# A decoder layer on one core: the causal mask added on the tensor engine instead of the vector engine

## The chip, the core and the metric

The kernel runs on one core of one Trainium2 chip. The time is that of the device, in microseconds (us), from one launch of the whole program. Five engines work side by side, each through its own queue in order: the tensor engine (PE; its weight loads, PEld, are listed apart), the vector engine (DVE), the scalar engine (ACT), GpSimd (POOL) and the sync engine (SP), which here issues the DMA transfers. They wait for one another through semaphores.

## The reference

```python
x = x + attention(layernorm(x), wq, wk, wv, wo)        # 16 heads of 128, causal, rotary
x = x + cross_attention(layernorm(x), ctx, ctx, gamma) # 8 heads of 32 over the hidden axis
x = x + experts(layernorm(x), router_w, router_b, expert_w, expert_b)
```

x is 16 sequences of 256 tokens by 512, float32. Only the first line is touched by the change:

```python
attn = einsum('bhqd,bhkd->bhqk', q, k) * scale
attn = where((k_pos > q_pos - 256) & (k_pos <= q_pos), attn, finfo.min)
attn = softmax(attn, axis=-1)
```

With 256 tokens the window of 256 never cuts anything, so the mask is the causal one.

## The kernel before

The program has three stages: self-attention (to about 1885 us), cross-attention (to about 2440 us), and the expert mix. The self-attention stage works in units. A unit is one group of four heads (of four groups) for one pair of sequences (of eight), so there are 32 units. A unit has 16 slots. In nearly every slot the tensor engine does one projection: 12 matmuls of 128x128 by 128x512 that accumulate in one bank of PSUM (q and k at L536 or L539 by which operand is loaded, v the same, the output projection at L560). Float32 is split into a rounded high part and a rest, so that three products (whi, wlo and the rest of x) give one exact enough product.

The attention proper is laid between the projections. A score step is one head of one sequence; there are 32 x 8 = 256 of them, one in every second slot. The 256 queries of a sequence stand in two tiles of 128. A score step computes only the blocks that the mask leaves: queries 0 to 127 against keys 0 to 127 (L570, columns 0 to 127 of a PSUM bank SC), and queries 128 to 255 against keys 0 to 255 (L571, columns 128 to 383). Two banks SC take turns. In both query tiles one block is on the diagonal and needs the triangular mask: columns 0 to 127 and columns 256 to 383.

Then in turn: the vector engine adds the mask (0 on and below the diagonal, -3e38 above it, a bf16 tile of 128x128) to both diagonal blocks in place in PSUM (L866), waits for its own add, and takes the negated maximum of each query tile (L871). The scalar engine computes the exponentials from PSUM with the sums (L705). The vector engine multiplies by the inverse sum (L876, L880). The tensor engine transposes the three blocks (L579), the scalar engine copies them out (L712), and the tensor engine multiplies them with v (L590, L591). The scalar engine rounds the result (L718) and the vector engine takes the rest (L885) for the output projection.

Beside that the vector engine multiplies q and k by the rotary tables (L845 to L847), and GpSimd adds the two products (L433), which gives qt and kt. It also adds the residual (L855) and, in the first seven units, normalises the next pair of sequences (L894 to L926), which the tensor engine transposes (L549).

The order on each engine is fixed by the slot number s: every engine runs through the same slots and does what the tables say for each. The tensor engine does scores(s // 2) in even slots ahead of the slot's projection, prob_transposes and weigh in odd slots ahead of it. GpSimd makes the constants (L412 to L425) after its first eight rests of weights. The tensor engine waits once, ahead of slot 0, until s_const says that all of them are made.

Of the kernel before, what the change touches and what calls it, by code (L numbers as in the profile page):

```python
# [13 lines left out]
P = 128  # L14
# [21 lines left out]
def attention_stages(nc, x, w_all, rope, xt, x1, ctx_in, ctx_t, gamma, sq, sk, mv2, mv3, x2, x2_at, cst):  # L36


    ident, mask = cst["ident"], cst["mask"]
    ctx = ExitStack()  # L40
    with ctx:
        def sb(name, shape, dt):
# [90 lines left out]
        s_blk = sem("a_blk")  # L133
        s_mul, s_rot = sem("a_mul"), sem("a_rot")
        s_vev = sem("a_vev")
        s_msk = sem("a_msk")
        s_sc, s_nmx, s_exp = sem("a_sc"), sem("a_nmx"), sem("a_exp")
        s_ri, s_pr = sem("a_ri"), sem("a_pr")
        s_pt, s_pte, s_pv = sem("a_pt"), sem("a_pte"), sem("a_pv")
# [270 lines left out]
        @block.gpsimd  # L410
        def _(pool):
            nc.gpsimd.memset(ident[:, :], 0.0).then_inc(s_const, 1)  # L412
            pool.wait_ge(s_const, 1)
            nc.gpsimd.affine_select(out=ident[:, :], in_=ident[:, :], compare_op=ALU.not_equal, fill=1.0, base=0,
                                    pattern=[[-1, P]], channel_multiplier=1).then_inc(s_const, 1)

            def constants():
                pool.wait_ge(s_const, 2)
                nc.gpsimd.memset(mask[:, :], 0.0).then_inc(s_const, 1)
                nc.gpsimd.memset(cst["ones"][:, :], 1.0).then_inc(s_const, 1)  # L420
                nc.gpsimd.memset(cst["tri"][:, :], 1.0).then_inc(s_const, 1)
                pool.wait_ge(s_const, 5)
                nc.gpsimd.affine_select(out=mask[:, :], in_=mask[:, :], compare_op=ALU.is_ge, fill=MASKED,
                                        base=0, pattern=[[-1, P]], channel_multiplier=1).then_inc(s_const, 1)
                nc.gpsimd.affine_select(out=cst["tri"][:, :], in_=cst["tri"][:, :], compare_op=ALU.is_ge, fill=0.0,  # L425
                                        base=0, pattern=[[1, P]], channel_multiplier=-1).then_inc(s_const, 1)

            def turn_add(kind, u, h):
                r = place[kind, u, h]
                pool.wait_ge(s_mul, r + 1)  # L430
                if u:
                    pool.wait_ge(s_sc, 8 * (u - 1) + 2 * h + 2)
                nc.gpsimd.tensor_tensor(qk["QK".index(kind)][h][:, :, :].rearrange("p b n -> p (b n)"), rot[r % 2][:, :],  # L433
                                        swp[r % 2][:, :], ALU.add).then_inc(s_rot, 1)

            def w_rest(g, kind, c):
                i = sequence(g, kind, c)
                pool.wait_ge(s_whi, i + 1)
                n = chunk_of(g, kind, c)
                nc.gpsimd.tensor_tensor(wlo[:, n, :], raw[:, i % 4, :], whi[:, n, :].bitcast(F32),  # L440
                                        ALU.subtract).then_inc(s_wlo, 1)

            def q_rest(m):
                pool.wait_ge(c_qhi, m + 1)
                nc.gpsimd.tensor_tensor(qp[m % 2][:, 1, :], xnq[:, :], qp[m % 2][:, 0, :].bitcast(F32),
                                        ALU.subtract).then_inc(c_qlo, 1)

            def k_rest(m):
                pool.wait_ge(c_khi, m + 1)
                nc.gpsimd.tensor_tensor(kp[m % 2][:, 1, :], cin[:, m % 3, :], kp[m % 2][:, 0, :].bitcast(F32),  # L450
                                        ALU.subtract).then_inc(c_klo, 1)

            def pair_sum(n, k):
                s = CB * n + 2 * k
                a, b = xprt[s % RING], xprt[(s + 1) % RING]
                pool.wait_ge(c_pv, s + 1)
                for h in range(XPT):
                    pool.wait_ge(c_exp, 4 * (s + 1) + h + 1)
                    nc.gpsimd.tensor_tensor(a[:, h, :], a[:, h, :], b[:, h, :], ALU.add).then_inc(c_add, 1)  # L459

            def x_residual(n):
                pool.wait_ge(c_on, n + 1)
                nc.gpsimd.tensor_tensor(x2[:, n, :], onm[:, :], x2[:, n, :], ALU.add).then_inc(c_x2, 1)

            def row_of_ones(i):
                nc.gpsimd.memset(kst[i][KS:KM, :, :].bitcast(F32), 1.0).then_inc(c_ones, 1)
                pool.wait_ge(c_ones, i + 2)

            for part in FIRST_WEIGHTS[:8]:
                w_rest(*part)  # L470
            constants()
            for s in range(-3, LAST + 1):
                if s - 1 in at and at[s - 1][0] in "QK":
                    turn_add(*at[s - 1])
                if s < 1:
                    w_rest(*FIRST_WEIGHTS[11 + s])
                for part in converted(s):
                    w_rest(*part)
                if s in (TAIL - 1, TAIL + 2, TAIL + 5):
                    q_rest((s - TAIL + 1) // 3)  # L480
                    k_rest((s - TAIL + 1) // 3)
                if s == TAIL + 8:
                    q_rest(3)
                    nc.gpsimd.memset(xones[:, :], 1.0).then_inc(c_ones, 1)
                    pool.wait_ge(c_ones, 1)
                    pool.wait_ge(s_blk, number["V", LASTU, 3] + 1)
                    row_of_ones(0)
                if s == TAIL + 11:
                    pool.wait_ge(s_rot, 2 * HG * UNITS)
                    pool.wait_ge(s_blk, number["K", LASTU, 3] + 1)  # L490
                    row_of_ones(1)
                    row_of_ones(2)
            for n in range(TILES + 2):
                if tile(n - 1):
                    pair_sum(n - 1, 1)
                if tile(n + 3):
                    k_rest(n + 3)
                if tile(n):
                    pair_sum(n, 0)
                if tile(n - 2):  # L500
                    x_residual(n - 2)
                if tile(n + 4):
                    q_rest(n + 4)

        @block.tensor
        def _(pe):
# [57 lines left out]
            def scores(a):  # L564
                u, h, b = a // 8, a % 8 // 2, a % 2
                pe.wait_ge(s_rot, place["K", u, h] + 1)
                if a >= 2:
                    pe.wait_ge(s_exp, 2 * a - 2)
                bank, qT, kT = SC[a % 2], qk[0][h][:, b, :], qk[1][h][:, b, :]
                nc.tensor.matmul(bank[:, 0:P], qT[:, 0:P], kT[:, 0:P], start=True, stop=True)  # L570
                nc.tensor.matmul(bank[:, P:3 * P], qT[:, P:2 * P], kT[:, 0:2 * P], start=True,  # L571
                                 stop=True).then_inc(s_sc, 1)

            def prob_transposes(a):
# [74 lines left out]
            pe.wait_ge(s_const, 2)  # L649
            for s in range(FIRST, LAST):  # L650
                if s == 0:
                    pe.wait_ge(s_const, 7)
                if s % 2 == 0 and 0 <= s // 2 < STEPS:
                    scores(s // 2)
                if s % 2 and 0 <= (s - 3) // 2 < STEPS:
                    prob_transposes((s - 3) // 2)
                if s % 2 and 0 <= (s - 5) // 2 < STEPS:
                    weigh((s - 5) // 2)
                if s in at:
                    kind, u, i = at[s]  # L660
                    if kind == "O":
                        out_projection(u, i)
                    else:
                        projection(kind, u, i)
                if s in turned:
                    turn(*turned[s][1:])
                if s == TAIL + MAX_AT:
                    max_transposes(0)
                for k in range(*SCORES_AT.get(s - TAIL, (0, 0))):
                    x_scores(k // 4, k % 4)  # L670
# [158 lines left out]
        def _(dve):  # L829
# [32 lines left out]

            def maxima(a):
                dve.wait_ge(s_sc, a + 1)
                diagonal = SC[a % 2][:, :].rearrange("p (t n) -> p t n", t=TB)[:, :, 0:P]
                nc.vector.tensor_tensor(diagonal, diagonal, mask[:, :].unsqueeze(1).broadcast_to([P, TB, P]),  # L866
                                        ALU.add).then_inc(s_msk, 1)
                dve.wait_ge(s_msk, a + 1)
                for t in range(TB):
                    lo, hi = (0, P) if t == 0 else (P, 3 * P)  # L870
                    nc.vector.tensor_reduce(nmx[:, a % 4, t:t + 1], SC[a % 2][:, lo:hi], AX.X, ALU.max,  # L871
                                            negate=True).then_inc(s_nmx, 1)
# [567 lines left out]
def decoder_layer(nc, x, ctx_in, ctx_t, w_all, gamma, router_w, router_b, expert_w, expert_b, rope, out):  # L1440
# [5 lines left out]
    with ctx:  # L1446
        def sb(name, shape, dt):
            return ctx.enter_context(nc.sbuf_tensor(name, shape, dt))

        cst = dict(ident=sb("ident", [P, P], F32), mask=sb("mask", [P, P], BF16),  # L1450
                   ones=sb("ones", [P, P], BF16), tri=sb("tri", [P, P], BF16))
        mv2 = sb("mv2", [P, TILES, 2], F32)
        mv3 = sb("mv3", [P, TILES, 2], F32)
# [43 lines left out]
```

## Time and profile before

| | |
|---|---|
| median of 3 runs | 2631.93 us (2631.4 to 2636.49) |
| the profiled execution | 2631.4 us, span 2629.7 us |
| tensor engine (PE) busy | 2512.0 us, 96% |
| weight loads (PEld) busy | 1885.8 us, 72% |
| vector engine (DVE) busy | 1875.7 us, 71% |
| scalar engine (ACT) busy | 958.9 us, 36% |
| GpSimd (POOL) busy | 861.5 us, 33% |
| granted clock of the tensor engine, mean | 0.98 |

A matmul record runs from its start to a modelled end, and matmuls overlap, so the pace is read from the distance between starts. A float32 matmul leaves two records and two loads. A row of the timeline merges records of one kind that follow each other: x2 are two of them, and the number before it is their common duration. What stands in brackets is how long the engine was idle ahead of the row, and which instruction ended that. Names are written without buffer numbers: sc is the bank of the scores, pj that of a projection, pr the probabilities.

### The profile page before, as it was taken

What the parts mean: (1) busy time and instruction counts of PE and PEld (TensorE: products, weight loads), DVE (VectorE), ACT (ScalarE), POOL (GpSimd) and SP (SyncE); (2) the same over time, 40 slices, a digit from 0 to 9 for tenths busy, and PEclk for the clock granted to TensorE, in tenths of its full rate; (3) what the DMA queues carried; (4) which work ended last, traced back from release to release, by engine and by line L of the source; (5) the groups of instructions that cost most, each with busy time, mean ns of one, the idle gap of its engine ahead of it and who ended that gap; (6) DMA issues with size and microseconds to landing.
All of it is one profiled execution on the core that took longest, in us unless ns stands there. A gap on an engine that the chain in (4) does not pass through costs nothing. (4 is left out here: it accounts for less than half of the span.)

```text
span 2629.7 us, 36626 instructions
## 1 busy us (share of the span) xinstructions
PE 2512.0 (96%) x12424; PEld 1885.8 (72%) x12424; DVE 1875.7 (71%) x3978; ACT 958.9 (36%) x2434; POOL 861.5 (33%) x696
## 2 busy tenths in 40 slices
PE   6999999999999999999999999999889999998894
PEld 5788888888888888888888888888634444442673
DVE  5887887666667666666766677777768878885657
ACT  2323223322222232222233222223257777776220
POOL 3211112321111232111123211122258888887000
PEclk8999999999999999999999999999989999999897
DMA  3222233221222222122222212222356676661003
GB/s 120 65 81 94 102 120 125 90 81 65 84 100 73 86 91 81 65 91 96 71 88 89 81 64 81 99 78 89 117 177 218 221 226 221 215 213 60 21 1 128
DMA packets 170150, 280.56 MB, mean 107 GB/s; under 512 B 15088, under 2 KB 81648, under 8 KB 169968
## 3 DMA queue, kind: packets, MB, share of 16 engines
q1 hardware_dynamic: 169968, 278.23, 31.4%
q8 instruction: 103, 1.69, 0.3%
q14 instruction: 79, 0.65, 0.1%
HBM read 185.37 MB, written 92.27 MB: 106 GB/s over the span
## 5 line engine op out<-in xcount | busy, mean ns | idle before, releaser
L539 PE MATMUL pj<-xnt,whi 128*128 128x512 f32 x2048 | 718.9, 412 | 7.3 <-DVE xnt L926 7.3
L705 ACT ACTIVATE pr<-sc,nmx 128x128 f32<-128x128 f32 (+1 forms) x512 | 210.6, 416 | 1011.2 <-DVE nmx L871 1008.1
L433 POOL TENSOR_TENSOR qt<-rot,swp 128x512 f32<-128x512 f32 x128 | 165.8, 1296 | 1038.0 <-DVE swp L847 1035.3
L539 PEld LDWEIGHTS pj<-xnt,whi 128*128 128x128 f32 x2048 | 388.1, 189 | 87.7 <-DVE xnt L926 8.1
L539 PE MATMUL pj<-xnt,wlo 128*128 128x512 f32 x1024 | 400.7, 391 | 0.0
L536 PE MATMUL pj<-whi,xnt 128*128 128x512 f32 x1024 | 358.5, 411 | 4.1 <-issue 4.1
L459 POOL TENSOR_TENSOR xprt<-xprt,xprt 128x512 f32<-128x512 f32 x256 | 320.6, 1284 | 83.6 <-PE ob L626 83.6
L762 ACT ACTIVATE xprt<-pj 128x512 f32<-128x512 f32 x512 | 290.8, 595 | 145.5 <-PE pj L615 143.9
L845 DVE TENSOR_TENSOR rot<-pj,trig 128x512 f32<-128x512 f32 x256 | 176.4, 689 | 137.2 <-PE pj L539 136.4
L955 DVE TENSOR_REDUCE xnmx<-sc 128x1 f32<-128x512 f32 x342 | 227.2, 680 | 65.0 <-PE sc L604 64.7
L433 POOL TENSOR_TENSOR kt<-rot,swp 128x512 f32<-128x512 f32 x128 | 164.8, 1287 | 304.4 <-DVE swp L847 304.4
L880 DVE TENSOR_SCALAR pr<-pr,rinv 128x128 f32<-128x128 f32 (+1 forms) x512 | 250.7, 531 | 9.0
L615 PE MATMUL pj<-qst,kst 98*128 98x512 f32 x512 | 213.1, 418 | 13.9 <-DMA qst<-xmlo 10.2
L536 PEld LDWEIGHTS pj<-whi,xnt 128*128 128x128 f32 x1024 | 193.2, 189 | 44.1 <-issue 4.5
L539 PEld LDWEIGHTS pj<-xnt,wlo 128*128 128x128 f32 x1024 | 194.9, 190 | 37.0
L560 PE MATMUL pj<-whi,ohi 128*128 128x512 f32 x512 | 218.9, 428 | 0.0
L560 PE MATMUL pj<-whi,olo 128*128 128x512 f32 x512 | 201.8, 394 | 0.0
L560 PE MATMUL pj<-wlo,ohi 128*128 128x512 f32 x512 | 199.7, 390 | 0.0
L536 PE MATMUL pj<-wlo,xnt 128*128 128x512 f32 x512 | 199.6, 390 | 0.0
L866 DVE TENSOR_TENSOR sc<-sc,mask 128x256 f32<-128x256 f32 x256 | 107.7, 421 | 109.5 <-PE sc L571 109.5
L855 DVE TENSOR_TENSOR xio<-pj,xio 128x512 f32<-128x512 f32 x128 | 88.3, 690 | 136.4 <-PE pj L560 136.4
L846 DVE TENSOR_TENSOR swp<-pj,trig 64x512 f32<-64x512 f32 x256 | 177.3, 692 | 3.4
(180 smaller groups left out, 4272.5 us busy)
## 6 DMA issues: line engine op xcount, KB each, us to landing
xnt<-xt_scratch SPq DMA_DIRECT2D x48, 1024.0 KB, 7.1
x_scratch<-xio SPq DMA_DIRECT2D x64, 512.0 KB, 3.6
xio<-x_scratch SPq DMA_DIRECT2D x48, 512.0 KB, 3.9
qst<-sq_scratch SPq DMA_DIRECT2D x192, 128.0 KB, 2.5
kst<-sk_scratch SPq DMA_DIRECT2D x192, 128.0 KB, 2.6
raw<-in_w_all_dram SPq DMA_DIRECT2D x64, 256.0 KB, 4.8
xt_scratch<-xnt SPq DMA_DIRECT2D x16, 1024.0 KB, 8.4
sq_scratch<-qp SPq DMA_DIRECT2D x32, 512.0 KB, 3.4
```

The source lines that it names most:

```text
L433: nc.gpsimd.tensor_tensor(qk["QK".index(kind)][h][:, :, :].rearrange("p b n -> p (b n)"), rot[r % 2][:, :], swp[r % 2][:, :], ALU.add).the ...
L459: nc.gpsimd.tensor_tensor(a[:, h, :], a[:, h, :], b[:, h, :], ALU.add).then_inc(c_add, 1)
L536: last = nc.tensor.matmul(bank[:, :], moving[:, i * P:(i + 1) * P], wpart[:, w, :], start=(k == 0), stop=(k == 3 * CB - 1))
L539: last = nc.tensor.matmul(bank[:, :], wpart[:, w, i * HD:(i + 1) * HD], moving, start=(k == 0), stop=(k == 3 * CB - 1))
L560: last = nc.tensor.matmul(PJ[n % 3][:, :], o[:, h, tok], w[:, CH_O + h, :], start=(h == 0 and k == 0), stop=(h == HG - 1 and k == 2))
L615: nc.tensor.matmul(XST[h % 2][:, :], kst[n % STACKS][0:KM, h, c * P:(c + 1) * P], qst[n % STACKS][0:KM, h, :], start=True, stop=True).then ...
L705: nc.scalar.activation(pr[:, a % 4, lo:hi], SC[a % 2][:, lo:hi], ACT.Exp, bias=nmx[:, a % 4, t:t + 1], accum_out=rsum[:, a % 4, t:t + 1]). ...
L762: nc.scalar.activation(xprt[s % RING][:, h, :], XST[h % 2][:, :], ACT.Exp).then_inc(c_exp, 1)
L845: nc.vector.tensor_tensor(ro, bank, table(slice(0, P), q), ALU.mult)
L846: nc.vector.tensor_tensor(sw[top], bank[low], table(low, q + 1), ALU.mult)
L880: nc.vector.tensor_scalar(pr[:, a % 4, lo:hi], pr[:, a % 4, lo:hi], rinv[:, a % 4, t:t + 1], None, ALU.mult).then_inc(s_pr, 1)
L955: nc.vector.tensor_reduce(xnmx[:, m % 2, k:k + 1], XSC[(4 * g + q) % 3][:, :], AX.X, ALU.max, negate=True).then_inc(c_mx, 1)
```

## The change

The mask add on the vector engine and its semaphore s_msk go. In their place the tensor engine accumulates the mask in PSUM: after each scores matmul one more matmul, with a new bf16 identity of 128x128 as the loaded operand and the mask as the streamed one, adds identity^T x mask to the diagonal block. GpSimd makes the identity with one memset and one select more, and s_const now counts to 9.

```diff
             def constants():
                 pool.wait_ge(s_const, 2)
+                nc.gpsimd.memset(identb[:, :], 0.0).then_inc(s_const, 1)
                 nc.gpsimd.memset(mask[:, :], 0.0).then_inc(s_const, 1)
...
-                pool.wait_ge(s_const, 5)
+                pool.wait_ge(s_const, 6)
+                nc.gpsimd.affine_select(out=identb[:, :], in_=identb[:, :], compare_op=ALU.not_equal, fill=1.0, base=0,
+                                        pattern=[[-1, P]], channel_multiplier=1).then_inc(s_const, 1)
...
-                nc.tensor.matmul(bank[:, 0:P], qT[:, 0:P], kT[:, 0:P], start=True, stop=True)
-                nc.tensor.matmul(bank[:, P:3 * P], qT[:, P:2 * P], kT[:, 0:2 * P], start=True,
+                nc.tensor.matmul(bank[:, 0:P], qT[:, 0:P], kT[:, 0:P], start=True, stop=False)
+                nc.tensor.matmul(bank[:, 0:P], identb[:, :], mask[:, :], start=False, stop=True)
+                nc.tensor.matmul(bank[:, P:3 * P], qT[:, P:2 * P], kT[:, 0:2 * P], start=True, stop=False)
+                nc.tensor.matmul(bank[:, 2 * P:3 * P], identb[:, :], mask[:, :], start=False,
                                  stop=True).then_inc(s_sc, 1)
...
                 if s == 0:
-                    pe.wait_ge(s_const, 7)
+                    pe.wait_ge(s_const, 9)
...
             def maxima(a):
                 dve.wait_ge(s_sc, a + 1)
-                diagonal = SC[a % 2][:, :].rearrange("p (t n) -> p t n", t=TB)[:, :, 0:P]
-                nc.vector.tensor_tensor(diagonal, diagonal, mask[:, :].unsqueeze(1).broadcast_to([P, TB, P]),
-                                        ALU.add).then_inc(s_msk, 1)
-                dve.wait_ge(s_msk, a + 1)
```

On the tensor engine, around the second score step of the program, these rows stood in a row before:

```order
L536 MATMUL pj<-whi,xnt_73 128x512
L570 MATMUL sc<-kt_63,qt_59 128x128 [waits a_rot]
L571 MATMUL sc<-kt_63,qt_59 128x256
L536 MATMUL pj<-whi,xnt_73 128x512 [waits a_mul,w_lo,a_llo]
L536 MATMUL pj<-wlo,xnt_73 128x512
```

and these stand there now (the streamed operand is named first, the loaded one second):

```order
L538 MATMUL pj<-whi,xnt_73 128x512
L572 MATMUL sc<-kt_63,qt_59 128x128 [waits a_rot]
L573 MATMUL sc<-mask,identb 128x128
L574 MATMUL sc<-kt_63,qt_59 128x256
L575 MATMUL sc<-mask,identb 128x128
L538 MATMUL pj<-whi,xnt_73 128x512 [waits a_mul,w_lo,a_llo]
L538 MATMUL pj<-wlo,xnt_73 128x512
```

Two matmuls are new, one behind each scores matmul, and nothing else changed its place; a row each is one instruction, and no wait was added. On the vector engine, in the unit in which the statistics of the next sequences (L894, L896) stand between score steps, it was before:

```order
L894 BN_STATS bn<-raw_49 128x6 [waits a_xl]
L896 BN_AGGR mv<-bn 128x2 [waits a_st1]
L866 TENSOR_TENSOR sc<-sc,mask 128x2x128 [waits a_sc]
L871 TENSOR_REDUCE nmx<-sc 128x1 [waits a_msk]
L871 TENSOR_REDUCE nmx<-sc 128x1
L894 BN_STATS bn<-raw_49 128x6 [waits a_xl]
```

and it is now:

```order
L894 BN_STATS bn<-raw_49 128x6 [waits a_xl]
L896 BN_AGGR mv<-bn 128x2 [waits a_st1]
L871 TENSOR_REDUCE nmx<-sc 128x1 [waits a_sc]
L871 TENSOR_REDUCE nmx<-sc 128x1
L894 BN_STATS bn<-raw_49 128x6 [waits a_xl]
```

The add and the wait for it are gone, and the first maximum waits for the scores itself.

## Rows read from the trace of the kernel before

**Rows 1.** The page, part 1: busy time of each engine.

```profile
PE 2512.0 (96%) x12424; PEld 1885.8 (72%) x12424; DVE 1875.7 (71%) x3978; ACT 958.9 (36%) x2434; POOL 861.5 (33%) x696
```

**Rows 2.** Stretches: length; busy us of PE, PEld, DVE, ACT, POOL; clock; DMA share, GB/s.

```profile
60.00:1880.00 1820.00, 1806.84 (x8871) 1513.89 (x8869) 1297.61 (x2786) 523.40 (x1600) 406.17 (x315) 1.00 0.25 88
1880.00:1955.00 75.00, 60.16 (x245) 32.90 (x245) 53.12 (x101) 28.65 (x57) 26.15 (x21) 0.89 0.44 144
...
80.00:84.00 4.00, 3.76 (x9) 2.98 (x10) 1.84 (x5) 2.08 (x7) 0.58 (x1) 0.50 0.66 221
...
2545.00:2590.00 45.00, 42.53 (x212) 33.46 (x211) 31.68 (x138) 7.17 (x12) 0.00 (x0) 1.00 0.00 1
...
2597.00:2600.00 3.00, 1.54 (x12) 0.98 (x10) 0.65 (x1) 0.60 (x1) 0.00 (x0) 0.50 0.00 0
```

**Rows 3.** Timeline of PE in a steady unit: start, duration, instruction.

```profile
609.96 0.38 PE L570 MATMUL sc<-kt,qt 128*128 128x128 f32 x2
610.18 0.60 PE L571 MATMUL sc<-kt,qt 128*128 128x256 f32 x2
...
610.84 0.39 PE L539 MATMUL pj<-xnt,wlo 128*128 128x512 f32 x1
611.07 0.63 PE L539 MATMUL pj<-xnt,whi 128*128 128x512 f32 x2
...
617.11 0.38 PE L570 MATMUL sc<-kt,qt 128*128 128x128 f32 x2
```

**Rows 4.** Timeline of PE: the first scores, and rows with idle time ahead.

```profile
35.81 0.38 PE L570 MATMUL sc<-kt,qt 128*128 128x128 f32 x2
...
66.29 0.49 PE L570 MATMUL sc<-kt,qt 128*128 128x128 f32 x2 [2.04 <-POOL kt L433]
...
78.26 0.49 PE L570 MATMUL sc<-kt,qt 128*128 128x128 f32 x2 [2.05 <-POOL kt L433]
...
80.24 0.79 PE L539 MATMUL pj<-xnt,whi 128*128 128x512 f32 x1 [0.94 <-DVE xnt L926]
...
498.49 0.67 PE L590 MATMUL ob<-prt,v 128*128 128x256 f32 x2 [1.55 <-DVE olo L885]
...
1877.33 0.67 PE L590 MATMUL ob<-prt,v 128*128 128x256 f32 x2 [1.55 <-DVE olo L885]
...
1879.97 0.55 PE L579 MATMUL tr<-ident,pr 128*128 128x128 f32 x3 [1.08 <-DVE pr L880]
```

**Rows 5.** Timeline of PEld (weight loads) in the same steady place.

```profile
610.07 0.30 PEld L571 LDWEIGHTS sc<-kt,qt 128*128 128x128 f32 x2
610.40 0.19 PEld L539 LDWEIGHTS pj<-xnt,whi 128*128 128x128 f32 x1
```

**Rows 6.** Timeline of PE near the end: the program's only bf16 matmuls.

```profile
2598.17 0.31 PE L1267 MATMUL f_rk<-tri,eqt 128*128 128x128 bf16 x1
2598.28 0.42 PE L1267 MATMUL f_rk<-ones,eqt 128*128 128x128 bf16 x2
```

**Rows 7.** Timeline of PEld around a one-column float32 matmul at full clock.

```profile
2551.00 0.30 PEld L1255 LDWEIGHTS f_cn<-count,same 128*128 128x128 f32 x2 [0.17 <-DVE ew L1405]
2551.22 0.19 PEld L1248 LDWEIGHTS f_z<-ewp,fhi 128*128 128x128 f32 x1
```

**Rows 8.** Groups by line: xcount, busy us, mean ns, idle before and its releaser.

```profile
L866 DVE TENSOR_TENSOR sc<-sc,mask 128x256 f32<-128x256 f32 x256 | 107.7, 421 | 109.5 <-PE sc L571 109.5
```

**Rows 9.** Timeline of DVE at the places of rows 4.

```profile
70.00 0.69 DVE L845 TENSOR_TENSOR rot<-pj,trig 128x512 f32<-128x512 f32 x1 [0.32 <-PE pj L539]
...
76.18 0.69 DVE L847 TENSOR_TENSOR swp<-pj,trig 64x512 f32<-64x512 f32 x1
76.79 0.41 DVE L866 TENSOR_TENSOR sc<-sc,mask 128x256 f32<-128x256 f32 x1
...
497.66 0.69 DVE L885 TENSOR_TENSOR olo<-ob,ohi 128x512 fp32r<-128x512 f32 x1 [3.64 <-ACT ohi L718]
...
1877.10 0.42 DVE L866 TENSOR_TENSOR sc<-sc,mask 128x256 f32<-128x256 f32 x1
```

**Rows 10.** Timeline of POOL: the last of the constants.

```profile
23.26 0.29 POOL L425 TENSOR_SCALAR_AFFINE_SELECT tri<-tri 128x128 bf16<-128x128 bf16 x1
```

More of the change, by code:

```diff
@@ L36, in attention_stages @@
 def attention_stages(nc, x, w_all, rope, xt, x1, ctx_in, ctx_t, gamma, sq, sk, mv2, mv3, x2, x2_at, cst):
-    ident, mask = cst["ident"], cst["mask"]
+    ident, identb, mask = cst["ident"], cst["identb"], cst["mask"]
     ctx = ExitStack()
@@ L135, in attention_stages @@
         s_vev = sem("a_vev")
-        s_msk = sem("a_msk")
         s_sc, s_nmx, s_exp = sem("a_sc"), sem("a_nmx"), sem("a_exp")
@@ L1448, in sb @@
             return ctx.enter_context(nc.sbuf_tensor(name, shape, dt))
-        cst = dict(ident=sb("ident", [P, P], F32), mask=sb("mask", [P, P], BF16),
+        cst = dict(ident=sb("ident", [P, P], F32), identb=sb("identb", [P, P], BF16), mask=sb("mask", [P, P], BF16),
                    ones=sb("ones", [P, P], BF16), tri=sb("tri", [P, P], BF16))
```

## The prediction

> **What bounds the kernel now.** I read four views. The page's first part comes first: the tensor engine is busy for 96% of the span, the vector engine for 71% [rows 1]. A busy tensor engine is not yet the bound, since the ends of its matmuls are modelled, so the second view is the table of stretches. From 60 to 1880 us, which is the attention stage with the change in it, the tensor engine is busy 1806.8 of 1820 us and the vector engine 1297.6 [rows 2]. The tensor engine stands still for 13.2 us there; all else is pace. The third view is its timeline in a steady place [rows 3]. A 512-column matmul starts 0.23 us after the one before it (610.84 to 611.07), with no gap. The two passes of the 128-column scores matmul (one float32 matmul leaves two records) take 0.22 us from 609.96 to 610.18, 0.11 each. From 610.18 to 610.84 stand the two 256-column passes and one projection matmul of 0.23, which leaves 0.43, or 0.215 a pass. From one score step to the next it is 7.15 us (609.96 to 617.11). The fourth view is the list of the places where the tensor engine was idle in that stretch. There are nine; rows 4 show six of them. **So whatever lengthens the tensor engine's own work in a score step is paid in full, and what shortens the vector engine's comes back only where one of the nine idle places hangs on it.**
>
> **The change part by part.**
>
> *Added on the tensor engine.* Each of the 256 score steps gets two bf16 matmuls with the identity as the loaded and the mask as the streamed operand, 128 columns each: 512 in all. The trace has no bf16 matmul at full clock, so the price is put together from three things: the identity's load, its own pass, and the load that follows it.
>
> The identity's load lies beside the float32 pass ahead of it. A load starts when the pass before its own starts: those of L571 begin at 610.07, with the second L570 pass, and the projection's at 610.40, with the second L571 pass [rows 5]. These passes last 0.11 and 0.215 us, so the identity's load has room and costs nothing; without that cover it would add what sticks out, which the upper bound holds.
>
> The own pass streams 128 columns. Ten bf16 matmuls of this size ran at a granted clock of 0.50, that is at the lower level of 1.2 GHz [rows 2], 0.11 us apart (2598.17 to 2598.28) [rows 6]. At full clock that is 0.055 us, an estimate from these rows.
>
> The load behind it is a 4-byte one again (q for L571, x or weights for the projection). By rows 5 it starts no earlier than the identity's pass. How long such a load takes is shown at L1255, at a granted clock of 1.00 [rows 2], where the tensor engine has one column to stream: its loads and the next one start at 2551.00 and 2551.22, two in 0.22 us [rows 7]. So the 0.055 us of the identity's pass lie inside a load of 0.11 us, and the pair costs 0.11. **512 x 0.110 = 56.3 us.**
>
> Both ends: no less than the columns, 0.055 each, 28 us; no more than a 512-column matmul with its load [rows 3], 0.23 each, 118 us. I take 0.11, to which the 128-column passes of rows 3 and the loads of rows 7 both point.
>
> *Removed from the vector engine.* 256 adds of 421 ns, 107.7 us, each with a wait behind it. In steady units they are off the path: ahead of 55 of them the vector engine had been idle for 109.5 us in all, waiting for these very matmuls [rows 8]. What comes back is read at the idle places one by one.
>
> At 66.29 and 78.26 the scores wait 2.04 and 2.05 us for k [rows 4]. The chain behind the second: the vector engine waits for a projection until 70.00, then runs without a gap to the last rope product of k at 76.18; the mask add that it did next stands behind that, at 76.79 [rows 9]. No add is in this chain, nor in the first, which has the same shape, so nothing comes back. The wait of 0.94 us at 80.24 does hang on the add at 76.79, and so does the one of 1.08 us at 1879.97 on the add at 1877.10, and one more behind it: at most 0.42 us each, 1.3 us in all. At 498.49, and at two more places like it, the wait is for an o remainder, ahead of which the vector engine itself was idle for 3.64 us [rows 9]; its relief gives nothing there. The wait at 1877.33 ends with an o remainder too, behind residual work in whose row stands no add.
>
> *Given back by the waits.* The 0.22 us of new work per step fall inside waits whose end another engine's chain sets. Seven such places, 1.5 us.
>
> *The clock.* Behind the wait at 80.24 the granted clock was 0.50 for at least 4 us [rows 2]; a shorter wait might save half of that, 2 us. I count nothing, and keep it in the range.
>
> *Set-up.* GpSimd makes the identity with a memset and a select more, about 0.3 us each by the row of the last select [rows 10]. The last select now starts at 23.26, the first scores matmul, the one that waits for all constants, at 35.81 [rows 4]: 12 us of cover. Nothing is paid, and the new tile of 256 bytes per partition moves no other work.
>
> **Sum:** 56.3 - 1.3 - 1.5 = 53.5 us. The profiled execution took 2631.4 us (span 2629.7), 0.5 under the median of 2631.93. 2631.4 + 53.5 = 2684.9: **2685 us**, 2.0% slower.
>
> **Rivals.**
>
> 1. *Only the columns of the pair count.* 512 x 0.055 = 28, less 2.8: 2631.4 + 25.4 = 2657. For it: loads and passes lie side by side everywhere in rows 3 and 5. Against: rows 7, where passes of one column could follow each other no faster than 0.11.
>
> 2. *The load behind the identity is drawn ahead in part.* With a pair at 0.08 it is 41 us, less 2.8: 2670. It needs every other float32 load to start before the identity's pass, which rows 5 do not show for any. The Trainium skill (TensorE: Matmul & The Clock Gate, Back-to-back issue gap) states for streams of load and matmul "N=128 → ~81 ns/MM"; by that rule, an estimate, the pairs come to 41.5 us and the kernel to 2670. The trace's float32 rows, at 0.11, do not agree, and no bf16 row at full clock tells.
>
> 3. *The identity's load is not covered, or the change of type costs a bubble.* The smallest unevenness in rows 3 is that a 512-column pass of rounded float32 takes 0.015 us more than a 256-column float32 pass; with that at each of four changes of type a step, 15 us more, 2700. With the identity's load exposed by half a float32 load (0.055) at each pair, 28 us more, 2713. For it: nothing in the trace goes from float32 to bf16 without a gap. Against: from the rounded float32 of the projection to the two-pass float32 of L570 there is none.
>
> 4. *The bf16 matmul runs in two passes, as float32 does.* Then a pair costs 0.22: 112.6 less 2.8, 2741. Against: of ten bf16 matmuls in the program there are ten records.
>
> 5. *The other side: the vector engine's relief empties the tensor engine's idle time.* Place: the 13.2 us up to 1880, and the crossing to the next stage, where 60.2 of 75 us are busy [rows 2] and the tensor engine waits for maxima, 14.8 us; with 2 us of clock, 30.0. If all of it went and a pair cost its columns alone: 2631.4 + 28.2 - 30.0 = 2630, not slower. It decides once a pair costs less than 30.0 / 512 = 0.059 us and every wait hung on an add. By rows 9 the long ones do not.
>
> **Chances.** Forecast 0.63; rival 1 0.12, rival 2 0.08, rival 3 0.11, rival 4 0.03, rival 5 0.03. The forecast's own range is 2678 to 2692 (a pair at 0.107 to 0.12 us, the clock at 80 either way). The range that should hold 8 in 10 takes in rival 2 and the lower part of rival 3: 2664 to 2704. A measurement tells some 0.2%, 5 us, from no change: faster by more than that 0.01 and within it 0.03 (rival 5, and cheap pairs with part of it), slower 0.96.
>
> **What would show it.** (a) 512 records of bf16 matmuls in the scores; 1024 is rival 4. (b) In the timeline, from the first scores pass to the second projection matmul 1.10 us where it was 0.88 (609.96 to 610.84); 0.99 is rival 1, 1.04 rival 2, 1.16 and more rival 3. (c) From one score step to the next 7.37 us instead of 7.15. (d) The vector engine busy some 107 us less, and the tensor engine still idle 10 us or more in the attention stage; near zero would be rival 5. (e) The waits at 66 and 78 still there, some 0.2 us shorter. (f) From the last attention row to the end of the span the same 750 us. The forecast is wrong if the attention stage grows by less than 40 or more than 70 us.

## The result, and the profile after

The changed kernel takes 2690.38 us (median of four runs, 2685.21 to 2694.75) against 2631.66: the ratio is 1.0219, with a 95% interval of 1.0205 to 1.0233. It is slower by 59 us, where 53.5 were forecast. The profiled execution took 2688.89 us with a span of 2687.1.

The page after, its first part (busy time, share of the span, instructions):

```profile
PE 2569.3 (96%) x12936; PEld 1913.9 (71%) x12936; DVE 1784.1 (66%) x3722; ACT 965.5 (36%) x2434; POOL 862.0 (32%) x698
```

Against [rows 1] the tensor engine has 512 records more (12936, was 12424) and 57.3 us more busy time, which is the growth of the span (57.4). The vector engine has 256 instructions and 91.6 us less. The added records by line, from the groups by line and form (busy us, mean ns | idle before):

```profile
L575 PE MATMUL sc<-mask,identb 128*128 128x128 bf16 x256 | 56.1, 219 | 0.0
L573 PE MATMUL sc<-mask,identb 128*128 128x128 bf16 x256 | 56.1, 219 | 0.0
L573 PEld LDWEIGHTS sc<-mask,identb 128*128 128x128 bf16 x256 | 25.1, 98 | 0.0
```

One record for each matmul, where a float32 one leaves two: these bf16 matmuls run in one pass. The loads at L575 are as many and as long as those at L573. The 219 ns are a modelled length; what a pair costs is in the distances. The timeline of the tensor engine after, in a steady place, answers to [rows 3]:

```profile
601.38 0.38 PE L572 MATMUL sc<-kt,qt 128*128 128x128 f32 x2
601.60 0.22 PE L573 MATMUL sc<-mask,identb 128*128 128x128 bf16 x1
601.65 0.65 PE L574 MATMUL sc<-kt,qt 128*128 128x256 f32 x2
602.14 0.22 PE L575 MATMUL sc<-mask,identb 128*128 128x128 bf16 x1
602.17 0.48 PE L562 MATMUL pj<-whi,ohi 128*128 128x512 f32 x1
602.48 0.39 PE L562 MATMUL pj<-wlo,ohi 128*128 128x512 f32 x1
...
608.77 0.38 PE L572 MATMUL sc<-kt,qt 128*128 128x128 f32 x2
```

From the first scores pass to the second projection matmul it is 1.10 us (601.38 to 602.48), where it was 0.88: two pairs, 0.11 each. From one score step to the next it is 7.39 us (601.38 to 608.77), where it was 7.15. So a step is 0.24 longer, of which 0.22 stand in the scores and 0.02 do not.

The weight loads at the same place, the view of [rows 5]:

```profile
601.49 0.10 PEld L573 LDWEIGHTS sc<-mask,identb 128*128 128x128 bf16 x1
601.60 0.30 PEld L574 LDWEIGHTS sc<-kt,qt 128*128 128x128 f32 x2
601.92 0.10 PEld L575 LDWEIGHTS sc<-mask,identb 128*128 128x128 bf16 x1
602.14 0.19 PEld L562 LDWEIGHTS pj<-whi,ohi 128*128 128x128 f32 x1
602.25 0.19 PEld L562 LDWEIGHTS pj<-wlo,ohi 128*128 128x128 f32 x1
```

The identity's load starts at 601.49, under the second L572 pass, and is covered. The float32 load of L574 starts at 601.60, with the identity's pass and not before, and the projection's at 602.14, with the second identity pass. The load after that one follows 0.11 later (602.25). Those two intervals of 0.11 us, 256 times, are 56 us of the result.

The places in the attention stage where the tensor engine waited, the view of [rows 4]:

```profile
66.42 0.49 PE L572 MATMUL sc<-kt,qt 128*128 128x128 f32 x2 [1.87 <-POOL kt L435]
...
78.60 0.49 PE L572 MATMUL sc<-kt,qt 128*128 128x128 f32 x2 [1.86 <-POOL kt L435]
...
80.25 0.50 PE L541 MATMUL pj<-xnt,whi 128*128 128x512 f32 x1 [0.56 <-DVE xnt L926]
...
508.64 0.67 PE L594 MATMUL ob<-prt,v 128*128 128x256 f32 x2 [0.83 <-DVE olo L885]
...
1934.95 0.55 PE L583 MATMUL tr<-ident,pr 128*128 128x128 f32 x3 [0.45 <-DVE pr L880]
```

The waits at 66 and 78 are there, 0.17 and 0.19 us shorter. The one at 80 went from 0.94 to 0.56 and the one at the stage's end from 1.08 to 0.45. The waits for an o remainder went both ways: the one at 498.49 from 1.55 to 0.83 (508.64), the next, at 958.37, from 1.16 to 2.08 (984.65). The stretches (length, busy us by engine, granted clock, DMA), for [rows 2]:

```profile
60.00:1935.00 1875.00, 1863.39 (x9377) 1541.80 (x9376) 1207.11 (x2534) 529.69 (x1600) 406.03 (x315) 1.00 0.25 85
...
80.00:84.00 4.00, 3.75 (x19) 3.16 (x20) 2.10 (x5) 2.45 (x8) 1.04 (x1) 1.00 0.67 221
```

In the attention stage the tensor engine is idle for 11.6 us (1875 minus 1863.39), was 13.2. The clock from 80 to 84 is 1.00, where it was 0.50. And the vector engine waits longer for the tensor engine (waits after: in total, times, longest):

```profile
DVE rot L849 <- PE pj L541: 211.1, 126, 5.5
DVE nmx L871 <- PE sc L575: 142.0, 61, 3.2
```

The time that the vector engine no longer spends on adds reappears as waiting, and most of it not at the scores: 142.0 us ahead of 61 maxima, where 109.5 us stood ahead of 55 adds [rows 8], and 211.1 us ahead of the rope products, where the same view of the kernel before has

```profile
DVE rot L845 <- PE pj L539: 136.4, 118, 5.7
```

### The profile page after: what moved, and what is told of

Read it like the earlier page. It is cut to its first block and busy times, and to the rows that moved or that the text cites. A ratio compares the mean times of both kernels' runs of the same rounds, so it can differ in the third digit from the quotient of the medians.

```text
span 2687.1 us, 37397 instructions
## 1 busy us (share of the span) xinstructions
PE 2569.3 (96%) x12936; PEld 1913.9 (71%) x12936; DVE 1784.1 (66%) x3722; ACT 965.5 (36%) x2434; POOL 862.0 (32%) x698
## 5 line engine op out<-in xcount | busy, mean ns | idle before, releaser
L541 PE MATMUL pj<-xnt,whi 128*128 128x512 f32 x2048 | 705.0, 406 | 6.5 <-DVE xnt L926 6.5
L538 PE MATMUL pj<-whi,xnt 128*128 128x512 f32 x1024 | 353.0, 406 | 4.0 <-issue 4.0
L849 DVE TENSOR_TENSOR rot<-pj,trig 128x512 f32<-128x512 f32 x256 | 176.6, 690 | 211.1 <-PE pj L541 211.1
L880 DVE TENSOR_SCALAR pr<-pr,rinv 128x128 f32<-128x128 f32 (+1 forms) x512 | 256.5, 545 | 9.0
L871 DVE TENSOR_REDUCE nmx<-sc 128x1 f32<-128x128 f32 (+1 forms) x512 | 158.4, 351 | 146.4 <-PE sc L575 142.0
L562 PE MATMUL pj<-whi,ohi 128*128 128x512 f32 x512 | 213.2, 416 | 0.0
```

Of the source, the lines that this page charges most:

```text
L538: last = nc.tensor.matmul(bank[:, :], moving[:, i * P:(i + 1) * P], wpart[:, w, :], start=(k == 0), stop=(k == 3 * CB - 1))
L541: last = nc.tensor.matmul(bank[:, :], wpart[:, w, i * HD:(i + 1) * HD], moving, start=(k == 0), stop=(k == 3 * CB - 1))
L562: last = nc.tensor.matmul(PJ[n % 3][:, :], o[:, h, tok], w[:, CH_O + h, :], start=(h == 0 and k == 0), stop=(h == HG - 1 and k == 2))
L849: nc.vector.tensor_tensor(ro, bank, table(slice(0, P), q), ALU.mult)
L880: nc.vector.tensor_scalar(pr[:, a % 4, lo:hi], pr[:, a % 4, lo:hi], rinv[:, a % 4, t:t + 1], None, ALU.mult).then_inc(s_pr, 1)
```

## The experiments

The first four ran on one chip beside the kernel before, which was at 2634.83 us there. "A step" is the distance between two score steps in steady units; in a trace most of them agree to 0.002 us, so it tells apart what the total times, with some 10 us between the runs of one kernel, do not.

**What is the vector add worth, with the pairs there?**

```diff
 def maxima(a): (in the changed kernel, MASKED halved)
     dve.wait_ge(s_sc, a + 1)
+    nc.vector.tensor_tensor(diagonal, diagonal, mask..., ALU.add).then_inc(s_msk, 1)
+    dve.wait_ge(s_msk, a + 1)
```

> Changed kernel, with the vector engine's mask add back (both add half the mask, so the sum is the same). It isolates what removing 107 us of vector work is worth. Theory (the tensor engine is the bound, the add is off its path): the distance between score steps stays 7.39 us in steady units, and the time is 1 to 5 us above the changed kernel, 2691 to 2695. Rival (the relief of the vector engine pays for part of the pairs): 10 us or more above it, 2700 to 2720.

Measured: 2690.64 us (2686.38 to 2693.51), ratio 1.0214 [1.0194, 1.0234]; the changed kernel is at 1.0219. The step is the same:

```profile
1206.01 0.38 PE L573 MATMUL sc<-kt,qt 128*128 128x128 f32 x2
...
1213.40 0.38 PE L573 MATMUL sc<-kt,qt 128*128 128x128 f32 x2
```

7.39 us again. With 107 us of vector work put back, no difference can be measured. The rival of 10 us or more is out. The forecast's own 1 to 5 us does not show, but with an interval of 5 us to either side it is not excluded.

**And without the pairs?**

```diff
 def maxima(a): (in the kernel before)
     dve.wait_ge(s_sc, a + 1)
-    nc.vector.tensor_tensor(diagonal, diagonal, mask..., ALU.add).then_inc(s_msk, 1)
-    dve.wait_ge(s_msk, a + 1)
```

> Kernel before, with the mask add taken away and nothing in its place; the causal mask is left out of the computation. Theory: 7.15 us between score steps, 1 to 5 us faster than before, 2627 to 2631. Rival (vector relief empties the tensor engine's idle places): 13 to 30 us faster, 2602 to 2618.

Measured: 2630.32 us, ratio 0.9986 [0.9974, 0.9997], 3.7 us by the ratio. Its waits, at the places of [rows 4]:

```profile
65.92 0.49 PE L569 MATMUL sc<-kt,qt 128*128 128x128 f32 x2 [2.04 <-POOL kt L432]
...
77.89 0.49 PE L569 MATMUL sc<-kt,qt 128*128 128x128 f32 x2 [2.05 <-POOL kt L432]
...
79.54 0.79 PE L538 MATMUL pj<-xnt,whi 128*128 128x512 f32 x1 [0.72 <-DVE xnt L921]
...
1879.82 0.55 PE L578 MATMUL tr<-ident,pr 128*128 128x128 f32 x3 [0.62 <-DVE pr L875]
```

2.04 and 2.05 us, to the digit of [rows 4]: no add is in their chains. The one at 80.24, which hangs on an add, fell from 0.94 to 0.72, and the one at the end of the stage from 1.08 to 0.62. The run also bounds every version that moves the mask away from the vector engine: 3.7 us (1 to 7 by the interval) is what the vector engine's relief is worth if nothing is put in its place.

**Both pairs behind both scores matmuls.**

```diff
-    matmul(bank[0:P], q, k, start=True);     matmul(bank[0:P], identb, mask)
-    matmul(bank[P:3P], q, k, start=True);    matmul(bank[2P:3P], identb, mask)
+    matmul(bank[0:P], q, k, start=True);     matmul(bank[P:3P], q, k, start=False)
+    matmul(bank[0:P], identb, mask);         matmul(bank[2P:3P], identb, mask)
```

> Changed kernel, with both mask matmuls of a step behind both scores matmuls, so that only one of them is followed by a 4-byte load and there are two changes of type a step instead of four. Theory (a pair costs the 4-byte load behind it, 0.12): the first costs its columns, 0.055, the second 0.12, so 0.175 a step instead of 0.24; 16 to 17 us faster than the changed kernel, 2672 to 2675. If a pair's cost were its own and not its neighbours': no change, 2690. A cost for changes of type predicts nearly the same as the theory here.

Measured: 2678.67 us, ratio 1.0167 [1.0147, 1.0188]; some 12 to 14 us faster than the changed kernel, where 16 were expected.

```profile
606.43 0.38 PE L572 MATMUL sc<-kt,qt 128*128 128x128 f32 x2
606.65 0.60 PE L573 MATMUL sc<-kt,qt 128*128 128x256 f32 x2
607.08 0.22 PE L574 MATMUL sc<-mask,identb 128*128 128x128 bf16 x1
607.14 0.22 PE L575 MATMUL sc<-mask,identb 128*128 128x128 bf16 x1
607.17 0.47 PE L541 MATMUL pj<-xnt,whi 128*128 128x512 f32 x1
607.48 0.39 PE L541 MATMUL pj<-xnt,wlo 128*128 128x512 f32 x1
...
613.77 0.38 PE L572 MATMUL sc<-kt,qt 128*128 128x128 f32 x2
```

The scores take 1.05 us (606.43 to 607.48), so 0.17 more than before, not 0.22: the second identity pass starts 0.06 after the first (607.08, 607.14), and only the one with a 4-byte load behind it costs 0.11. The step is 7.34 (606.43 to 613.77), again 0.02 above 7.15 + 0.17.

**One mask matmul of 256 columns for both blocks.** The lines taken out are those of the experiment before.

```diff
-    matmul(bank[0:P], identb, mask);         matmul(bank[2P:3P], identb, mask)
+    matmul(diagonal, identb, mask.unsqueeze(1).broadcast_to([P, 2, P]))   # both diagonal blocks
```

> Changed kernel, with one mask matmul of 256 columns over both diagonal blocks behind both scores matmuls: as many columns, half the loads. Theory (the 4-byte load behind is the price, the columns are inside it): 0.12 a step instead of 0.24, 7.27 us between score steps, 31 us faster than the changed kernel, 2659 to 2661. Rival (columns plus a cost per change of type, 0.055 per 128 columns and 0.032 per change): 0.11 + 0.065 = 0.175 a step, 2673.

Measured: 2655.28 us (2649.71 to 2660.25), ratio 1.0081 [1.0056, 1.0105].

```profile
1204.88 0.38 PE L572 MATMUL sc<-kt,qt 128*128 128x128 f32 x2
...
1219.39 0.38 PE L572 MATMUL sc<-kt,qt 128*128 128x128 f32 x2
```

Two steps in 14.51 us: the step is 7.25, so 0.10 more than before instead of 0.24, with as many mask columns. Columns plus changes of type would have given 7.33. The run further down with a single mask matmul of 128 columns in the same place (ahead of the projection) has the same step, 7.253 us on average in both traces: 128 columns more cost nothing. This is the best way found to have the mask on the tensor engine, and it is still 0.8% slower than the kernel before.

**Fewer columns, more columns.** These three ran together, beside the kernel before at 2632.94 us.

```diff
-    matmul(bank[0:P],   identb, mask[:, 0:P]);  matmul(bank[2P:3P],    identb, mask[:, 0:P])
+    matmul(bank[0:16],  identb, mask[:, 0:16]); matmul(bank[2P:2P+16], identb, mask[:, 0:16])
```

> Changed kernel, with both mask matmuls of a step cut to the first 16 of their 128 columns; the mask is left out of the other 112. Theory (the pair costs the 4-byte load behind it): no change, 7.38 to 7.39 us between score steps in steady units, 2686 to 2691. Rival (columns plus a cost per change of type): 0.047 less for each of the two, 7.30 between steps, 2666.

```diff
-    matmul(bank[2P:3P], identb, mask)
+    matmul(bank[P:3P],  identb, [zeros | mask])     # 256 columns
```

> Changed kernel, with the second mask matmul widened from 128 to 256 columns (the mask tile has 128 columns of zero ahead of it, so the scores are the same). Theory: a pass of 256 columns lasts 0.107, as long as the 4-byte load behind it, so no change, 7.39 to 7.40 us between score steps, 2690. Rival (columns count): 0.055 more, 7.45, 2704.

Measured: 2688.39 us with 16 columns (1.0206 [1.0169, 1.0244]) and 2690.96 us with 256 (1.0216 [1.0186, 1.0246]). With 16 columns:

```profile
1200.47 0.38 PE L572 MATMUL sc<-kt,qt 128*128 128x128 f32 x2
1200.69 0.17 PE L573 MATMUL sc<-mask,identb 128*128 128x16 bf16 x1
...
1207.87 0.38 PE L572 MATMUL sc<-kt,qt 128*128 128x128 f32 x2
```

and with 256 in the second one:

```profile
1205.05 0.38 PE L572 MATMUL sc<-kt,qt 128*128 128x128 f32 x2
...
1212.44 0.38 PE L572 MATMUL sc<-kt,qt 128*128 128x128 f32 x2
```

7.40 and 7.39 (7.393 on average in both): an eighth of the columns or twice as many in one of the two, and the step does not move. The loads behind the second identity pass, with 16 columns and with 256:

```profile
1201.24 0.19 PEld L562 LDWEIGHTS pj<-whi,ohi 128*128 128x128 f32 x1
1201.35 0.19 PEld L562 LDWEIGHTS pj<-wlo,ohi 128*128 128x128 f32 x1
```

```profile
1205.81 0.19 PEld L541 LDWEIGHTS pj<-xnt,whi 128*128 128x128 f32 x1
1205.92 0.19 PEld L541 LDWEIGHTS pj<-xnt,wlo 128*128 128x128 f32 x1
```

In both the first 4-byte load takes 0.11 us until the next can start. These two runs settle that the columns are not the price. The pair costs the float32 load behind it, and up to 256 columns ride along. A change of type that took 0.11 us by itself and hid the columns would give the same steps, and no run here separates the two; for the load speaks that [rows 7] show the same 0.11 us where no type changes.

**Four more identity matmuls, with bf16 loads behind them.**

```diff
     matmul(bank[0:P], identb, mask)
+    for _ in range(4): matmul(bank[P:2P], identb, zeros)
     matmul(bank[2P:3P], identb, mask)
```

> The kernel with both mask matmuls adjacent (7.34 us between score steps, 2679 us), with four more identity matmuls of 128 columns between them that add zeros. Each is followed by another bf16 load, so this measures what a bf16 load and pass cost where no 4-byte load stands behind. Theory: the columns alone, 0.055 each, 7.56 between steps, 2735. Rival (a stream of load and pass runs at 0.081 each, the rule of the Trainium skill, TensorE: Matmul & The Clock Gate, Back-to-back issue gap): 7.66, 2762. If any load costs 0.107: 7.77, 2790.

Measured: 2727.78 us, ratio 1.0356 [1.0318, 1.0394].

```profile
605.03 0.38 PE L572 MATMUL sc<-kt,qt 128*128 128x128 f32 x2
...
605.74 0.39 PE L576 MATMUL sc<-mask,identb 128*128 128x128 bf16 x4
605.96 0.22 PE L577 MATMUL sc<-mask,identb 128*128 128x128 bf16 x1
...
612.58 0.38 PE L572 MATMUL sc<-kt,qt 128*128 128x128 f32 x2
```

Four matmuls in 0.22 us (605.74 to 605.96), 0.056 each from start to start, load included; by the step, 7.55 against 7.34 with the adjacent pairs, it is 0.053 each, since the projection row behind came out 0.01 us shorter. The 81 ns of the Trainium skill's rule (TensorE: Matmul & The Clock Gate, Back-to-back issue gap) do not fit here; the formula for a single gap in the same section, by which 128 columns come to an estimate of 55.8 ns, does. The same instruction costs 0.055 us with a bf16 load behind it, and 0.11 with a 4-byte one. The time came out 7 us below the 2735 expected; both runs (2724.26 and 2731.3) lie below it.

**Where do the 0.02 us go?** Beside the kernel before at 2636.3 us in this job.

```diff
 e8: only the second mask matmul is kept     e9: only the first is kept
-    matmul(bank[0:P], identb, mask)             ...
     ...                                     -    matmul(bank[2P:3P], identb, mask)
```

> Changed kernel with only the second of the two mask matmuls of a step, behind the 256-column scores pass and ahead of the projection; the first diagonal block goes without its mask. If both pairs cost alike (0.12): 7.27 us between score steps, 2660. If each costs the 4-byte load of 0.110 and the 0.020 us a step that the pairs leave in the projection row come only with two of them: 7.25 to 7.26, 2657.

> Changed kernel with only the first mask matmul of a step, between the two scores matmuls; the second diagonal block goes without its mask. If both pairs cost alike: 7.27 us between score steps, 2660. If the 0.020 us in the projection row is owed to the matmul just ahead of it, this one is without it, 7.26, and the other has it whole, 7.28.

Measured: 2663.24 us (1.0113 [1.0065, 1.0161]) and 2661.81 us (1.0108 [1.0063, 1.0152]). The second alone:

```profile
1206.94 0.38 PE L572 MATMUL sc<-kt,qt 128*128 128x128 f32 x2
1214.20 0.38 PE L572 MATMUL sc<-kt,qt 128*128 128x128 f32 x2
```

and the first alone:

```profile
1202.27 0.38 PE L572 MATMUL sc<-kt,qt 128*128 128x128 f32 x2
1209.55 0.38 PE L572 MATMUL sc<-kt,qt 128*128 128x128 f32 x2
```

Steps of 7.26 (7.25 on average) and 7.28: 0.10 and 0.13 more than before, together 0.23 and not the 0.24 of both. Averaged over 40 steps, from the first scores pass to the second projection matmul, either alone adds 0.11 us. What differs is the row of eleven 512-column matmul distances behind that: 2.52 us before, 2.54 with the first alone, with both, with both adjacent and with 16 or 256 columns; 2.51 with the second alone and with the merged one; 2.53 with four more. So the rest is not owed to the matmul that stands just ahead of the projection, and the second expectation of the last run, as a cause, falls: its 7.28 was forecast for the other kernel. Inside the row the distances are not equal. Averaged over 178 steps and counted from the second projection matmul, the row of the changed kernel runs through 229, 233, 236, 224, 231, 236, 228, 233, 231 ns and one of 227 (the last distance, to the transposes, is 233 in every kernel). The kernel before enters this series at its fourth member (224) and has four of 227; the second mask matmul alone, and the merged one, enter it at the eighth (233) and have eight of 227. So the 0.02 us are a longer run-in of the row and not a slower pace: three more of its first members, 698 ns, in place of three of 227. The row behind the transposes and the product with v runs through the whole series in every one of these kernels, the one before included. What sets where a row enters is open.

## Why the prediction was right, and where it was off

**The bound.** The stage was paced by the tensor engine, as read from [rows 2, 3]: 107 us of vector work taken away or put back changed the time by 3.7 us in one place and by nothing that can be measured in the other.

**The price of a pair, 0.110 us.** Right in each of its three parts. The identity's load is covered (601.49, under the second pass of L572). The own columns, 0.055, are hidden: 16 or 256 of them cost the same. The 4-byte load behind, 0.11, is paid, as [rows 7] had shown with one column: 1.10 us instead of 0.88 in the scores. 512 x 0.110 = 56.3 us is what stands there in the trace. That it is the load, and not the change of type, rests on the rows of loads.

**The term that was mis-sized** is "512 x 0.110 = 56.3 us" as the whole cost of the added matmuls. The step grew by 0.240 and not 0.220, since the projection's row behind it got 0.020 longer: 256 x 0.240 = 61.4 us. The trace before shows that such rows differ, which the prediction did not use: its projection rows behind the scores take 2.29 us over ten distances and those behind the transposes 2.31. Which of the two the pairs would bring about, it does not show.

**The vector engine's relief, 1.3 us.** The places were read rightly. The waits at 66 and 78 did not change with the add taken away, while in the run without mask the one at 80.24 fell by 0.22 and the one at 1879.97 by 0.46, a little more than the 0.42 said to be the most. The amount is too small for the times of these runs: with the pairs there, none was measured.

**Given back by the waits, 1.5 us.** At 66 and 78 it was 0.17 and 0.19 a place against the 0.22 that were said; but the waits for an o remainder moved by up to 0.9 us either way, and besides the short wait for k at 566.92 (0.37, now 0.20 at 579.09) a new one of 0.50 came up at 1055.37. Over the stage the idle time went from 13.2 to 11.6 us, all causes together, where this term and the last were put at 2.8.

**The clock at 80**, counted at nothing and kept in the range: it stayed at 1.00 in the profiled execution of the changed kernel. The first unit of eight steps there took 58.74 us (35.46 to 94.20, from the starts of the scores), where it took 60.72, although it holds 1.9 us of new work. In the run with the add put back the clock did fall there, and the first unit took 63.05; in the run with 16 columns, which has the changed kernel's step and no add, it was at 0.50 from 68 to 71 and from 82 to 84, and the unit took 61.78. That is worth some 3 to 4 us, and comes and goes between kernels of equal step.

**The sum of the profiled executions**, 2688.9 - 2631.4 = 57.5 us: 61.2 for the 255 distances between steps, 3.9 back in the first unit (0.7 in the shorter waits at 66, 78 and 80, the rest goes with the clock), some 1.5 back, net, at the changes of weights and at the end of the stage, 2.0 more behind the last score step (from its start to the span's end 751.6 us before, 753.6 after), and 0.3 back since the first scores pass starts that much earlier (35.46 against 35.81). The 1.5 is not all waits: behind the one at 1418.88 the clock was at 0.50 before (1420.4 to 1423.8), and in the changed kernel it was at 1.00 behind the wait that answers to it (1462 to 1470). Of the 2.0 no cause is known. The timeline after has a wait of 1.6 us for a transfer of k rows in the cross-attention, which the kernel before has not, but the run without mask has it as well and takes 751.1 us for the stretch; over all the kernels here it lasts 749.5 to 757.9.

So the total is in part luck: the steps were put 5 us too low and the waits' gift about 1 too high, and a clock that was counted at nothing gave most of that back in the profiled execution.

**Two of the signs** missed. (d) said 107 us less on the vector engine, and it was 91.6. Its busy time counts overlapping records once, and the products with the inverse sum (L880) took 7 us more; the run without mask, with no pair in it, has 90.6 us less. (f) said the same 750 us behind the last attention row, and it was 2.0 us more behind the last score step.

**The rivals.** Only the columns count (rival 1), a pace of 0.08 (rival 2) and two passes (rival 4) are each excluded by a run or a record count. A cost for changes of type on top of the load (rival 3) is not seen: four changes or two, the scores segment is explained by loads and columns to 0.01 us. Rival 5 needed the relief to reach the long waits, and it did not.

## What to carry to other kernels

When work moves onto a tensor engine that is already the bound, price the weight load that follows the new matmul, not its columns: a small bf16 matmul laid between 4-byte ones costs a whole 4-byte load (0.11 us here), while the same one beside others of its kind costs 0.055, and columns up to the length of that load (256 of them here) are free. So gather such matmuls behind each other, or better into one wide one (0.10 a step here instead of 0.24), and ahead of that ask what the relieved engine is worth: leave the work out altogether and time it. Here that gave 3.7 us, less than any of the ways of doing it on the tensor engine costs.

## What the runs showed of the hardware

A bf16 load and a pass of 128 columns, repeated, take 0.056 us at full clock from start to start; the record of such a load is 98 ns long against 187 to 193 of a float32 one in the same place. And a row of identical 512-column matmuls averages 228 to 231 ns each, by what stands ahead of it: it runs through one and the same series of distances between 224 and 236 ns before it settles at 227, and enters it earlier or later. In one place of one kernel this repeats from step to step; the cause is open.
